# Second norm's subtract and scale on GpSimd, and the routing two steps later, in a gated cross-attention and mixture-of-experts kernel

## The chip, the cores and the metric

The kernel runs on one core of one Trainium2 chip. The metric is the device time of one execution in microseconds. The kernel before was run three times: 4606.91, 4611.73 and 4616.03 us, with a median of 4611.73 us. The profiled execution took 4608.01 us by itself; its span, from the first instruction to the last, is 4606.3 us.

## The reference, cut to what matters

```python
# x, ctx: (16, 512, 512) f32; 16 heads of 32 channels; 8 experts, top 2, hidden size 1024
x = x + tanh(g_xattn) * attention(layernorm(x), ctx, ctx, w_q, b_q, ..., w_o, b_o)      # x1
h = layernorm(x)                                                                       # x2, the second norm
scores = softmax(h @ gate_w.T); top_scores, sel = top_k(scores, 2)
y = grouped_swiglu(h sorted by expert, counts, w1, w2, w3)       # silu(h @ w1) * (h @ w3) @ w2
out = scatter_add(y * top_scores)
x = x + tanh(g_ffn) * out
```

layernorm is (v - mean) / sqrt(var + 1e-5) over the 512 channels, without weights. The change concerns only the second norm, (x1 - mean) * rstd, and the time at which its result is transposed and routed.

## The kernel before, in words

The program has three stages in a row. `project_qkv` makes Q, K and V for the 16 batches. `attend_and_route` computes the attention, and on the way the output projection, the residual, the second norm, the expert choice and the storing of the rows in expert order. `run_experts` runs the tiles of the experts and adds their rows to the output. The change touches the middle stage only.

`attend_and_route` keeps every operation in an order written out by hand. Each engine runs `slot(b, h)` for 16 heads h of each batch b, and each slot has four steps kb (blocks of 128 rows), so there are 64 steps in a batch. Step n means head n // 4, kb n % 4; the constants `..._AT` say with `divmod(n, KB)` in which step a side job runs. In each step the following happens.

- TensorE runs a smax matmul (scores of the head four ahead, L946) into one of two PSUM buffers `smax_ps`, and an st matmul (transposed scores of the head two back, L954) into one of two buffers `st_ps`. In the fourth step of each head it runs eight pv matmuls (probabilities times values, L989).
- VectorE reduces each smax block to its row maxima (`m_cols`, L795). The smax matmul of step n has to wait until the reduce of step n - 2 is done, as there are two buffers (`max_done`).
- ScalarE makes the exponentials of each st block (L722). The st matmul of step n waits for the exponential of step n - 2. ScalarE also stages the pv result (L730, first step of an odd head).

The side jobs of the batch before (c = b - 1) are put between these, in each engine's own order, behind the step's reduce on VectorE, behind the step's exponential on ScalarE and behind the step's matmuls on TensorE:

- out projection in steps 27 to 42, residual and row statistics (L827, L829) in steps 31, 35, 39, 43;
- `moments` on VectorE in step 44 (L835 to L843), seven operations on 128x4 elements, and then on GpSimd the power -1/2 (L688);
- `norm2` on VectorE in steps 45 and 46, two operations each on 128x512 elements (L851), which wait for the power (`rstd2_ready`) in step 45 and write `xr`;
- `turn_x2` on TensorE in steps 48 to 51: in each, four transposes (L1021) into one of two buffers `work_two`; the first waits for all four norms (`xn2_ready`), the third and fourth for a copy by ScalarE (`x2t_copy`, L750, in the same steps);
- `gate_logits` on TensorE in step 53 (L1027), VectorE's copy of the logits in step 55 (L814), `turn_logits` on TensorE in step 56 (L1033; it waits for that copy), `route_scores` on VectorE in step 57 (L873, L875), the exponential of the gate on ScalarE in step 58 (L746), and `route_mask` on VectorE in step 59 (L883 to L905): nineteen dependent operations on 128x32 elements or fewer, and the first waits for that exponential;
- `rank` on TensorE in step 3 and `route_slots` on VectorE in step 5 of the next batch, and then eight indirect stores by GpSimd.

GpSimd also multiplies the heads' outputs by the reciprocals of their sums (L681, an odd head's last step), makes the low part of that product (L685, behind ScalarE's `ot_hi`, L741) and copies V (L673). SyncE's queue stores x1 to DRAM at head 12 (L622), which waits for `xn2_ready`; in the same slot it then places the row maxima (L596) and spreads the reciprocals (L603, L606).

The loop runs with attention beside the side jobs for b = 1 to 15. The side jobs of the last batch, at b = 16, run alone in the tail of the stage.

Of the kernel before, what the change touches and what calls it, by code (L numbers as in the profile page):

```python
# [18 lines left out]
ALU = mybir.AluOpType  # L19
# [308 lines left out]
def attend_and_route(nc, x, q_parts, k_parts, v_raw, recip_dram, wo_t, bv, bo, gates, gate_w_t, consts, x1_rows,  # L328
# [8 lines left out]
    B, S, D = x.shape  # L337
# [3 lines left out]
    KB = S // P  # L341
    TT = S // P
    KT = D // P
# [7 lines left out]
    with ExitStack() as ctx:  # L351
# [42 lines left out]
        x1 = x_res  # L394
# [3 lines left out]
        small = sb("small", [P, 8, TT])  # L398
        neg_half = sb("neg_half2", [P, TT])
        xr = sb("xr", [P, TT, RW])  # L400
# [28 lines left out]
        group_begun = sem("group_begun")  # L429
# [14 lines left out]
        rstd2_ready = sem("rstd2_ready")  # L444
        xn2_ready = sem("xn2_ready")
# [12 lines left out]
        rows_stored = sem("rows_stored")  # L458
# [15 lines left out]
        def at_least(eng, semaphore, value):  # L474

            if not (isinstance(value, int) and value <= 0):
                eng.wait_ge(semaphore, value)
# [10 lines left out]
        def past_first(b):  # L488

            return not isinstance(b, int) or b >= 2  # L490
# [18 lines left out]

        PROJECT_AT = [divmod(27 + 4 * t + g, KB) for t in range(TT) for g in range(NG)]  # L510
        RESIDUAL_AT = [divmod(31 + 4 * t, KB) for t in range(TT)]
        MOMENTS_AT, *NORM_AT = [divmod(44 + n, KB) for n in range(3)]
        TURN_AT = [divmod(48 + k, KB) for k in range(KT)]
        X2T_AT = [divmod(48 + k, KB) for k in range(KT)]
        LOGITS_AT = divmod(53, KB)
        TAKE_LOGITS_AT, TURN_LOGITS_AT, SCORES_AT, EXP_AT, MASK_AT = [divmod(55 + n, KB) for n in range(5)]

        RANK_AT, SLOTS_AT = (0, 3), (1, 1)

# [129 lines left out]
        @block.gpsimd  # L649
        def _(pool):  # L650
            pool.memset(neg_half[:], -0.5).then_inc(const_ready, 1)
            pool.memset(zero_rows, 0.0).then_inc(const_set, 1)

            pool.wait_ge(const_ready, 1)
            pool.wait_ge(const_set, 1)
            pool.memset(f32(kst[SK:SK + 1, :, :]), 1.0).then_inc(const_ready, 1)
            pool.wait_ge(const_ready, 2)
            for i in range(2):
                pool.memset(v_ones[i][:], 1.0).then_inc(const_ready, 1)
            pool.wait_ge(const_ready, 4)  # L660

            def slot(b, h):
                first, tail = isinstance(b, int) and b <= 0, isinstance(b, int) and (b >= B or b < 0)
                c = b - 1
                n = h // GH - 2
                G = NG * b + n
                if h in (1, 6) and not tail:

                    i = h // 6
                    pool.wait_ge(v_loaded, 16 * (2 * b + i + 1))  # L670
                    at_least(pool, pair_done, PAIRS * b - PAIRS // 2 * (1 - i))
                    pool.sem_inc(v_begun, 1)
                    pool.tensor_copy(v_ones[i][:, :, :, 0:HD], v_in[:].rearrange("p k (h c) -> p k h c", c=HD)).then_inc(v_ready[i], 1)  # L673
                for kb in range(KB):
                    if group_exists(b, n):
                        if h % GH == 1 and kb == 3:
                            part = n % 2
                            group_stacked(pool, o_stacked, 32, G)
                            pool.wait_ge(recip_spread[part], 16 * groups_of_parity(b, n))
                            at_least(pool, ot_lo_ready, G)  # L680
                            pool.tensor_tensor(o_t[:], o_pack[:, part, :], recip_rows[:, part, :], ALU.mult).then_inc(o_norm_ready, 1)  # L681
                        if h % GH == 3 and kb == 0:
                            g = (h // GH - 2) % NG
                            pool.wait_ge(ot_hi_ready, G + 1)
                            pool.tensor_tensor(ot_lo[:, g, :], o_t[:], f32(ot_hi[:, g, :]), ALU.subtract).then_inc(ot_lo_ready, 1)  # L685
                    if (h, kb) == MOMENTS_AT and not first:
                        pool.wait_ge(var_eps2_ready, b)
                        pool.tensor_tensor(small[:, 7, :], small[:, 6, :], neg_half[:], ALU.pow).then_inc(rstd2_ready, 1)  # L688
                if 2 <= h < 2 + 2 * TT and past_first(b):
                    send_rows(b - 2, h - 2)  # L690

            def send_rows(c, n):

                if n == 0:
                    pool.wait_ge(slots_ready, c + 1)
                    pool.sem_inc(rows_sent, 1)
                pool.indirect_dma_start(rows, bass.IndirectOffsetOnAxis(slot_u[:, n // TT, n % TT:n % TT + 1], 0),
                                        xr[:, n % TT, :], None).then_inc(rows_stored, 16)

            run(pool, slot)  # L700
            for n in range(2 * TT):
                send_rows(B - 1, n)
# [52 lines left out]
        def _(dve):  # L755
# [30 lines left out]
            def slot(b, h):  # L786
                first, tail = isinstance(b, int) and b <= 0, isinstance(b, int) and (b >= B or b < 0)
                u, c = H * b + h, b - 1
                for kb in range(KB):
                    if head_exists(b, h + AHEAD):  # L790
                        n, j = divmod(h + AHEAD, GH)
# [4 lines left out]
                    if h % GH == 0 and kb == 1 and group_exists(b, h // GH - 2):  # L796

                        n = h // GH - 2
# [4 lines left out]
                    if not first:  # L803
                        if (h, kb) in RESIDUAL_AT:
                            residual(b, RESIDUAL_AT.index((h, kb)))
                        if (h, kb) == MOMENTS_AT:
                            moments(b)
                        if (h, kb) in NORM_AT:
                            n = 2 * NORM_AT.index((h, kb))
                            norm2(b, range(n, n + 2))  # L810
                        if (h, kb) == TAKE_LOGITS_AT:
                            dve.wait_ge(gated, b + 1)
                            at_least(dve, logits_turned, c)
                            dve.tensor_copy(logits_t[:], work_ps).then_inc(logits_t_ready, 1)  # L814
                        if (h, kb) == SCORES_AT:
                            route_scores(b)
                        if (h, kb) == MASK_AT:
                            route_mask(b)
# [12 lines left out]
            def moments(b):  # L831
# [9 lines left out]
                dve.tensor_scalar(small[:, 5], small[:, 2], 1.0 / D, EPS, ALU.mult, ALU.add).then_inc(ln_step, 1)  # L841
                dve.wait_ge(ln_step, LN_STEPS * b)
                dve.scalar_tensor_tensor(small[:, 6], small[:, 4], 0.25, small[:, 5], ALU.mult, ALU.add).then_inc(var_eps2_ready, 1)  # L843

            def norm2(b, blocks):
                if 0 in blocks:
                    dve.wait_ge(rstd2_ready, b)

                    at_least(dve, rows_stored, 2 * TT * 16 * (b - 1))
                for t in blocks:  # L850
                    dve.tensor_scalar(xr[:, t, 0:D], x1[:, t, :], small[:, 3, t:t + 1], small[:, 7, t:t + 1],  # L851
                                      ALU.subtract, ALU.mult).then_inc(xn2_ready, 1)

            def wide(ap):

# [71 lines left out]
        def _(pe):  # L927
# [8 lines left out]
            def slot(b, h):  # L936
                first, tail = isinstance(b, int) and b <= 0, isinstance(b, int) and (b >= B or b < 0)
                u, c = H * b + h, b - 1
                for kb in range(KB):
# [24 lines left out]
                    if not first:  # L964
                        if (h, kb) in PROJECT_AT:
                            n = PROJECT_AT.index((h, kb))
                            out_projection(b, n // NG, n % NG)
                        if (h, kb) in TURN_AT:
                            turn_x2(b, TURN_AT.index((h, kb)))
                        if (h, kb) == LOGITS_AT:  # L970
                            gate_logits(b)
# [478 lines left out]
```

## Time and profile before

| | us |
|---|---|
| runs, median (lowest to highest) | 4611.73 (4606.91 to 4616.03) |
| profiled execution | 4608.01 |
| its span | 4606.3 |
| TensorE matmul busy | 4392.1 (95%) |
| TensorE weight load busy | 3405.8 (74%) |
| VectorE busy | 2010.6 (44%) |
| ScalarE busy | 1527.2 (33%) |
| GpSimd busy | 696.3 (15%) |

All times in the profile are microseconds from the start of the span unless marked ns. PE is TensorE, PEld its weight load, DVE VectorE, ACT ScalarE, POOL GpSimd and SP SyncE. Matmuls are pipelined, so that a matmul of 512 columns shows 0.4 or 0.5 us while the next one starts some 0.23 us later: distances between starts are read for TensorE, not durations. The middle stage lies between about 610 and 2169 us.

### The profile page before, as it was taken

Reading aid. Unit: us, or ns where it says so; the run is one execution under the profiler, and the core shown is the slowest. Engines: PE = TensorE matmul, PEld = TensorE weight load, DVE = VectorE, ACT = ScalarE, POOL = GpSimd, SP = SyncE. Lnnn points to the kernel's source line nnn. Section 1 sums busy time; section 2 is a strip of 40 time slices with the busy share of each in tenths; the row PEclk is TensorE's granted clock in tenths of the full one; section 3 lists DMA queues with packets and bytes.
Section 4 is the critical chain, followed back from the end, with each engine's and each line's share of the span. In section 5 each row is a group of like instructions: output and inputs, shape, how many; then the busy total and the mean of one; then the engine's idle time right before and its main releaser. Section 6 shows DMA issues by size and latency. Waiting matters only on the chain.

```text
span 4606.3 us, 73277 instructions
## 1 busy us (share of the span) xinstructions
PE 4392.1 (95%) x25418; PEld 3405.8 (74%) x25419; DVE 2010.6 (44%) x3935; ACT 1527.2 (33%) x2992; POOL 696.3 (15%) x542
## 2 busy tenths in 40 slices
PE   8999979999999999994999999999999999999999
PEld 7878834444444444442899999999999999999998
DVE  5555446666666666662323223233232232423322
ACT  2222224544444444441323223232232232323222
POOL 0000011222222222222102011102020020200100
PEclk9999979999999999996999999999999999999999
DMA  6666654544454455533212111213122131211111
GB/s 214 197 202 209 199 153 130 152 148 151 149 150 148 139 152 151 151 112 129 91 37 87 27 36 32 82 32 91 27 78 46 27 89 34 87 30 39 27 29 31
DMA packets 266601, 471.39 MB, mean 102 GB/s; under 512 B 47175, under 2 KB 67015, under 8 KB 266568
## 3 DMA queue, kind: packets, MB, share of 16 engines
q1 hardware_dynamic: 223528, 349.86, 25.9%
q0 software_dynamic: 43040, 121.13, 10.1%
q8 instruction: 16, 0.26, 0.0%
q14 instruction: 17, 0.14, 0.0%
HBM read 276.23 MB, written 176.82 MB: 98 GB/s over the span
## 4 chain that ended last, share of the span: by engine, by line
PE 52%; DMA 0%; DVE 0%; issue 0%; SPq 0%; ACT 0%; POOL 0%; ACTq 0%; POOLq 0%; DVEq 0%
PE up_ps L1365 11%; PE up_ps L1367 11%; PE up_ps L1366 11%; PE down_ps L1379 6%; PE down_ps L1381 6%; PE down_ps L1380 6%; PE turn_m_ps L1349 1%; DMA rows<-pad 0%; DMA xg<-rows 0%; DMA ident_m<-in_ident_dram 0%; POOL out_dram L1205 0%; DVE up_lo L1307 0%; ACT L1247 0%; ACT up_hi L1247 0%; SPq L1168 0%
## 5 line engine op out<-in xcount | busy, mean ns | idle before, releaser
L1365 PE MATMUL up_ps<-xt_hi,up_hi 128*128 128x256 f32 x4416 | 1237.4, 280 | 5.5 <-DVE up_lo L1307 5.5
L1367 PE MATMUL up_ps<-xt_lo,up_hi 128*128 128x256 f32 x4416 | 1233.0, 279 | 0.0
L1366 PE MATMUL up_ps<-xt_hi,up_lo 128*128 128x256 f32 x4416 | 1232.7, 279 | 0.0
L795 DVE TENSOR_REDUCE m_cols<-smax_ps 128x1 f32<-128x512 f32 x1024 | 671.9, 682 | 498.5 <-PE smax_ps L946 496.2
L1365 PEld LDWEIGHTS up_ps<-xt_hi,up_hi 128*128 128x128 f32 x4416 | 829.5, 188 | 9.1 <-issue 5.9
L1367 PEld LDWEIGHTS up_ps<-xt_lo,up_hi 128*128 128x128 f32 x4416 | 830.9, 188 | 0.0
L1366 PEld LDWEIGHTS up_ps<-xt_hi,up_lo 128*128 128x128 f32 x4416 | 826.7, 187 | 3.2
L722 ACT ACTIVATE p_exp<-st_ps 128x512 f32<-128x512 f32 x1024 | 593.0, 598 | 705.3 <-PE st_ps L954 694.4
L1326 DVE TENSOR_TENSOR h_raw<-gated_half,up_ps 128x256 f32<-128x256 f32 x552 | 232.2, 421 | 1119.3 <-ACT gated_half L1266 1119.2
L946 PE MATMUL smax_ps<-kst,qst 96*128 96x512 f32 x1024 | 477.8, 467 | 79.0 <-DVE m_cols L795 67.5
L1266 ACT ACTIVATE gated_half<-up_ps 128x256 f32<-128x256 f32 x552 | 211.5, 383 | 946.0 <-PE up_ps L1367 944.9
L1205 POOL DMA_INDIRECT out_dram<-y,id_u x138 | 214.4, 1554 | 2027.5 <-DVE y L1316 1988.8
L989 PE MATMUL pv_ps<-p_exp,v_ones 128*64 128x512 f32 x2048 | 516.6, 627 | 0.0
L946 PEld LDWEIGHTS smax_ps<-kst,qst 96*128 96x128 f32 x1024 | 197.5, 193 | 369.3 <-DVE m_cols L795 248.9
L1379 PE MATMUL down_ps<-down_hi,h_hi 128*128 128x512 f32 x1104 | 441.1, 400 | 0.0
L1381 PE MATMUL down_ps<-down_lo,h_hi 128*128 128x512 f32 x1104 | 435.2, 394 | 0.0
L1380 PE MATMUL down_ps<-down_hi,h_lo 128*128 128x512 f32 x1104 | 435.1, 394 | 0.0
L954 PE MATMUL st_ps<-qst,kst 97*128 97x512 f32 x1024 | 420.3, 411 | 5.5 <-ACT p_exp L722 4.5
L1266 ACT ACT_TABLE_LOAD x69 | 88.5, 1283 | 775.1 <-PE up_ps L1367 775.0
L1316 DVE TENSOR_SCALAR y<-down_ps,id_weight 128x512 f32<-128x512 f32 x140 | 104.3, 749 | 505.1 <-PE down_ps L1381 505.1
L989 PEld LDWEIGHTS pv_ps<-p_exp,v_ones 128*64 128x64 f32 x2048 | 128.3, 140 | 247.0 <-issue 237.1
L1321 DVE TENSOR_TENSOR h_lo<-h_raw,h_hi 128x256 fp32r<-128x256 f32 x552 | 281.0, 509 | 11.4 <-ACT h_hi L1261 0.4
(176 smaller groups left out, 5095.3 us busy)
## 6 DMA issues: line engine op xcount, KB each, us to landing
xg<-rows SPq DMA_DIRECT2D x70, 512.0 KB, 4.0
qst<-q_parts SPq DMA_DIRECT2D x128, 256.0 KB, 3.9
kst<-k_parts SPq DMA_DIRECT2D x128, 256.0 KB, 3.8
up_raw<-in_w_dram POOLq DMA_DIRECT2D x32, 1024.0 KB, 7.0
ctx_raw<-in_ctx_t_dram SPq DMA_DIRECT2D x16, 1024.0 KB, 6.8
x_tok<-in_x_dram SPq DMA_DIRECT2D x16, 1024.0 KB, 9.3
k_parts<-kst_hi SPq DMA_DIRECT2D x64, 256.0 KB, 6.2
k_parts<-kst_lo SPq DMA_DIRECT2D x64, 256.0 KB, 5.8
```

The source lines that it names most:

```text
L722: act.activation(p_exp[:, (h - 2) // 2 % 2, h % 2, kb, :], st_ps[:, kb % 2, :], ACT.Exp, scale=SCALE).then_inc(exp_done, 1)
L795: dve.tensor_reduce(m_cols[:, n % 2, KB * j + kb:KB * j + kb + 1], smax_ps[:, kb % 2, :], AX_X, ALU.max).then_inc(max_done, 1)
L946: pe.matmul(smax_ps[:, kb % 2, :], qst[0:SK, hf, blk], kst[0:SK, hf, :], start=True, stop=True).then_inc(smax_done, 1)
L954: pe.matmul(st_ps[:, kb % 2, :], kst[0:SK + 1, hw, blk], qst[0:SK + 1, hw, :], start=True, stop=True).then_inc(st_done, 1)
L989: last = pe.matmul(pv_ps[2 * HD * t:2 * HD * t + 2 * HD, :], v_ones[half][:, kb, hv + t, :], p_exp[:, par, t, kb, :], start=(kb == 0), sto ...
L1266: act.activation(gated_half[:, m % 2, :], up_ps[:, m % RING, 0, :], ACT.Silu).then_inc(silu_ready, 1)
L1365: pe.matmul(out, up_hi[:, w, k, cols], xt_hi[:, k, :], start=(k == 0), stop=False)
L1366: pe.matmul(out, up_lo[:, w, k, cols], xt_hi[:, k, :], start=False, stop=False)
L1367: last = pe.matmul(out, up_hi[:, w, k, cols], xt_lo[:, k, :], start=False, stop=(k == KT - 1))
L1379: pe.matmul(down_ps[:, t, :], h_hi[:, m, tok], down_hi[:, m, :], start=(m == 0), stop=False)
L1380: pe.matmul(down_ps[:, t, :], h_lo[:, m, tok], down_hi[:, m, :], start=False, stop=False)
L1381: last = pe.matmul(down_ps[:, t, :], h_hi[:, m, tok], down_lo[:, m, :], start=False, stop=(m == MB - 1))
```

## The change

The four subtract-and-scale operations leave VectorE and run on GpSimd, directly behind its power, in step 44. GpSimd has taken over the waits that stood ahead of them. The transposes move from steps 48-51 to 50-53, the gate logits from 53 to 55, and the five routing steps from 55-59 to 57-61. `rank` and `route_slots` stay in steps 3 and 5 of the next batch.

```diff
-        MOMENTS_AT, *NORM_AT = [divmod(44 + n, KB) for n in range(3)]
-        TURN_AT = [divmod(48 + k, KB) for k in range(KT)]
-        X2T_AT = [divmod(48 + k, KB) for k in range(KT)]
-        LOGITS_AT = divmod(53, KB)
-        TAKE_LOGITS_AT, TURN_LOGITS_AT, SCORES_AT, EXP_AT, MASK_AT = [divmod(55 + n, KB) for n in range(5)]
+        MOMENTS_AT = divmod(44, KB)
+        TURN_AT = [divmod(50 + k, KB) for k in range(KT)]
+        X2T_AT = [divmod(50 + k, KB) for k in range(KT)]
+        LOGITS_AT = divmod(55, KB)
+        TAKE_LOGITS_AT, TURN_LOGITS_AT, SCORES_AT, EXP_AT, MASK_AT = [divmod(57 + n, KB) for n in range(5)]
...
                     if (h, kb) == MOMENTS_AT and not first:
                         pool.wait_ge(var_eps2_ready, b)
                         pool.tensor_tensor(small[:, 7, :], small[:, 6, :], neg_half[:], ALU.pow).then_inc(rstd2_ready, 1)
+                        pool.wait_ge(rstd2_ready, b)
+                        pool.sem_inc(group_begun, 1)
+                        at_least(pool, rows_stored, 2 * TT * 16 * (b - 1))
+                        pool.sem_inc(group_begun, 1)
+                        for t in range(TT):
+                            pool.tensor_scalar(xr[:, t, 0:D], x1[:, t, :], small[:, 3, t:t + 1], small[:, 7, t:t + 1],
+                                               ALU.subtract, ALU.mult).then_inc(xn2_ready, 1)
...
-                        if (h, kb) in NORM_AT:
-                            n = 2 * NORM_AT.index((h, kb))
-                            norm2(b, range(n, n + 2))
...
-            def norm2(b, blocks):
-                if 0 in blocks:
-                    dve.wait_ge(rstd2_ready, b)
-
-                    at_least(dve, rows_stored, 2 * TT * 16 * (b - 1))
-                for t in blocks:
-                    dve.tensor_scalar(xr[:, t, 0:D], x1[:, t, :], small[:, 3, t:t + 1], small[:, 7, t:t + 1],
-                                      ALU.subtract, ALU.mult).then_inc(xn2_ready, 1)
```

## Rows read from the trace of the kernel before

**Rows 1.** The page: the granted clock of TensorE in 40 slices, tenths.

```profile
PEclk9999979999999999996999999999999999999999
```

**Rows 2.** Waits from 860 to 2050 us: who for whom, total us, times, longest.

```profile
PE smax_ps L946 <- DVE m_cols L795: 59.6, 26, 4.0
```

**Rows 3.** Timeline, a batch's steps 45 to 48: start, us, engine, line, operation, [idle before].

```profile
1234.70 0.69 DVE L795 TENSOR_REDUCE m_cols<-smax_ps 128x1 f32<-128x512 f32 x1
1234.85 1.04 POOL L688 TENSOR_TENSOR small<-small,neg_half 128x4 f32<-128x4 f32 x1 [1.36 <-DVE small L843]
...
1237.98 0.50 PE L946 MATMUL smax_ps<-kst,qst 96*128 96x512 f32 x1
```

**Rows 4.** Timeline, steps 48 to 56 of the same batch.

```profile
1238.59 0.66 PE L1021 MATMUL work_ps<-cst,xr 128*128 128x128 f32 x4
...
1241.76 0.60 SPq L596 DMA_DIRECT2D qst<-m_rows  x1
...
1244.07 0.48 PE L946 MATMUL smax_ps<-kst,qst 96*128 96x512 f32 x1
...
1245.19 1.07 PE L1027 MATMUL work_ps<-wo_raw,gw_wide 128*32 128x512 f32 x8
...
1247.93 0.68 DVE L814 COPY logits_t<-work_ps 128x512 f32<-128x512 f32 x1
...
1249.18 0.50 PE L946 MATMUL smax_ps<-kst,qst 96*128 96x512 f32 x1
...
1249.75 0.95 PE L1033 MATMUL work_ps<-pick_logits,logits_t 128*128 128x8 f32 x8
```

**Rows 5.** Timeline, step 59 of the same batch to step 0 of the next.

```profile
1253.20 0.17 DVE L883 TENSOR_REDUCE r<-rt 128x4 f32<-128x32 f32 x1
...
1253.77 1.27 POOL L685 TENSOR_TENSOR ot_lo<-o_t,ot_hi 128x512 fp32r<-128x512 f32 x1 [0.94 <-ACT ot_hi L741]
...
1254.06 1.03 DVE L888 TENSOR_TENSOR rt<-rt,r 128x32 f32<-128x32 f32 x1
1254.34 0.50 PE L946 MATMUL smax_ps<-kst,qst 96*128 96x512 f32 x1
...
1254.99 1.03 POOL L673 COPY v_ones<-v_in 128x1024 f32<-128x1024 f32 x1
...
1256.08 0.60 ACT L722 ACTIVATE p_exp<-st_ps 128x512 f32<-128x512 f32 x1
...
1258.70 1.29 DVE L795 TENSOR_REDUCE m_cols<-smax_ps 128x1 f32<-128x512 f32 x2
...
1259.45 0.80 PE L946 MATMUL smax_ps<-kst,qst 96*128 96x512 f32 x1 [3.92 <-DVE m_cols L795]
...
1264.98 0.50 PE L946 MATMUL smax_ps<-kst,qst 96*128 96x512 f32 x1
```

**Rows 6.** Timeline, TensorE in steps 60, 62 and 0 one batch later.

```profile
1348.16 0.50 PE L946 MATMUL smax_ps<-kst,qst 96*128 96x512 f32 x1
...
1353.17 0.50 PE L946 MATMUL smax_ps<-kst,qst 96*128 96x512 f32 x1 [3.80 <-DVE m_cols L795]
...
1357.80 0.50 PE L946 MATMUL smax_ps<-kst,qst 96*128 96x512 f32 x1
```

**Rows 7.** Timeline, a head without side jobs: its reduces and the next head's smax.

```profile
1279.51 2.57 DVE L795 TENSOR_REDUCE m_cols<-smax_ps 128x1 f32<-128x512 f32 x4 [1.84 <-PE smax_ps L946]
...
1283.68 0.50 PE L946 MATMUL smax_ps<-kst,qst 96*128 96x512 f32 x1
```

**Rows 8.** Durations (ns: min/median/max) of the norm on VectorE and of GpSimd's copy of V.

```profile
L851 DVE TENSOR_SCALAR xr<-x_res,small x64: 534/540/547, 770.8 to 2140.4; 128x512 f32<-128x512 f32 x64
...
L673 POOL COPY v_ones<-v_in x32: 1029/1038/1053, 634.8 to 2040.8; 128x1024 f32<-128x1024 f32 x32
```

**Rows 9.** Timeline, the tail of the stage: first and last operation of the mask.

```profile
2150.86 0.19 DVE L883 TENSOR_REDUCE r<-rt 128x4 f32<-128x32 f32 x1 [0.29 <-ACT rt L746]
...
2154.67 0.17 DVE L905 TENSOR_SCALAR tok_id<-tok_id 128x4 f32<-128x4 f32 x1
```

## The prediction

> **What bounds the kernel now.** I read the page's slices first: the granted clock has a 9 in nearly every slice of the middle stage and never a 10 [rows 1], so something makes TensorE's clock fall for a moment there again and again. The second view is the list of waits over thirteen batches. What holds a matmul of TensorE is above all VectorE's reduce of the row maxima: 59.6 us, the longest wait 4.0 us [rows 2]. The third is the timeline of one batch, to see which of these waits are long. Two places stand out. One is small: around the moments the smax matmuls come late by half a microsecond. The other is head 15: VectorE starts the routing mask at 1253.20 and is back at its reduces only at 1258.70; TensorE stands idle for 3.92 us, until 1259.45, and comes back on the lower clock: its smax matmul shows 0.80 us where others show 0.50 [rows 5]. That repeats in each of the 15 batches that have attention beside the side jobs; in the next batch the wait is 3.80 us [rows 6]. Head 15 takes 1264.98 - 1254.34 = 10.64 us in one and 1357.80 - 1348.16 = 9.64 in the other [rows 5, 6], mean 10.14; a head without side jobs takes some 4.7 (its smax 0.54 ahead of 1279.51, the next head's at 1283.68 [rows 7]). So the place that decides is the mask, which the change moves by two steps.
>
> **The change part by part.** I place the new steps on the batch of rows 3 to 5, with these units: a step's smax and st are 0.47 us of matmul; VectorE's reduces come every 0.65 us (four in 2.57, the first 0.54 after the head's first smax [rows 7]); pv with its surroundings makes the fourth step of a plain head 2.52.
>
> *Norms off VectorE, steps 44 to 48.* Gone are four operations of 0.54 us [rows 8], 2.0 us of VectorE. What they delayed is the reduces of steps 46 and 47. But smax 47 waited for the reduce of 1234.70, which stood behind the moments, and these stay; pv 47 follows, and smax 48, at 1237.98, needs only the reduce of step 46, which was done by then in either order [rows 3]. Head 11 thus keeps its length: 0.
>
> *Norms on GpSimd.* The power ends at 1235.89 [rows 3]; behind it stand four operations of length c. No tensor_scalar on GpSimd is in the trace. From below, c is not under 0.52 us, half of its copy of twice the columns; from above I take 1.27, its operation with two inputs on 128x512 (L685) [rows 5, 8]. One tensor input makes it like the copy, two operations and two per-partition scalars make it dearer; I take 0.80. The Trainium skill speaks against the change here: in "GPSIMD Engine Reference", section "8. Key points", VectorE is about twice as fast for elementwise work. By that, as an estimate from VectorE's 0.54 us, c is 1.08, inside my bounds, and the sum would be 9 us higher (0.5 us of wait in each batch, 1.1 in the tail). Behind these four on GpSimd's queue there is nothing until L681 in step 55, fifteen microseconds later, so nobody else waits. SyncE's store of x1 waits for them too, and behind it on that queue stand the row maxima, sent at 1241.76 before [rows 4], and perhaps 1 us earlier now, and then the reciprocals. With c = 0.8 the norms end at 1239.1, so nothing is held; with c = 1.27, at 1241.0, the maxima are held for a few tenths, and they are used two heads later. If they were later than that by some 4 us, TensorE would wait for them at head 14.
>
> *Transposes and logits, heads 12 and 13.* Four transposes are 0.60 to 0.66 us of TensorE, the logits 1.07 [rows 4]. Moving them between heads changes no total: head 12 loses two transposes and head 13 gets two, and the logits stay in head 13, now behind pv. Step by step: smax 49 at +0.57, the transpose of the maxima, smax 50 at +1.27 (reduce 48), the first transpose of x2 could start at +1.75 = 1239.73, smax 51 at +2.4, then pv and the second transpose in 2.9: head 12 is 5.3 (was 1244.07 - 1237.98 = 6.09). Head 13: 1.05 + 1.05 + 0.55 + 2.42 + 1.07 = 6.15 (was 5.11) [rows 4]. Sum +0.27 us. The first transpose waits for GpSimd only if 4c is over 1239.73 - 1235.89 = 3.84 us, c over 0.96. At c = 1.27 the wait is 1.3 us.
>
> *Logits turned, head 14.* The copy of the logits stood in step 55, behind which TensorE had its pv matmuls, so the wait of the turn in step 56 was hidden. Now copy and turn are in steps 57 and 58 with only two steps' matmuls between: copy behind reduce 57, +1.83 to +2.5; the turn, ready from about +1.75, waits until +2.6; it takes 0.95 [rows 4]; then smax 59 at +3.55 and the pv step, 2.5. Head 14 becomes 6.05 where it was 1254.34 - 1249.18 = 5.16 [rows 4, 5]: +0.9 us.
>
> *The mask, head 15.* Before, it stood behind reduce 59. Its wait for TensorE was covered from 1253.20 only by what was left of pv 59 and two steps, until about 1255.5. Now it stands behind reduce 61. TensorE then still has smax 62 and 63, st 62 and 63, and the whole pv of step 63 before smax 64 needs a later reduce. On head 15's own clock: reduces 60 and 61 end at +1.83; the gate's exponential takes the place that exponential 61 had on ScalarE, at +1.74 (1256.08 - 1254.34 [rows 5]), and ends at about +2.0; the mask starts at +2.03. Two prices for it: in the tail it takes 2154.84 - 2150.86 = 3.98 us [rows 9]; in the batch it took 1258.70 - 1253.20 = 5.50, because its operations L888 and L889 lasted 1.03 and 0.94 us in place of 0.19 [rows 5]. L888 ended just after GpSimd's L685 (1255.04), L889 just after its copy L673 (1256.02). The Trainium skill has that as a rule: in "SBUF — State Buffer", section "SBUF: two separate sides", a VectorE instruction with two SBUF inputs and a GpSimd instruction that reads SBUF take turns on a shared pair of ports, for a whole instruction. The trace agrees. In the new order L685 still follows ScalarE's `ot_hi` of step 59, 0.57 us ahead of smax 60 (1253.77 against 1254.34 [rows 5]); with smax 60 at 1255.5 it and the copy behind it run from 1254.9 to 1257.2, while the mask starts at 1237.98 + 5.3 + 6.15 + 6.05 + 2.03 = 1257.5: they no longer meet, and I take 3.98. Then the mask ends at +6.0, reduce 62 at +6.65, smax 64 starts at +6.7. TensorE, free at +5.1 (st 63 waits for exponential 61, delayed by the gate's), waits 1.6 us in place of 3.9. I take no loss of clock behind a wait so much shorter. Head 15: 6.7 for 10.14, -3.44 us. If the meeting with GpSimd stays, 8.2.
>
> *Next batch.* rank needs the mask in step 3; it is ready before smax 64. 0.
>
> **Sum.** 0.27 + 0.9 - 3.44 = -2.27 us a batch, times 15 = -34. The tail is serial and the steps cost nothing, but four norms of 0.8 stand for four of 0.54 [rows 8], and one engine hands over to another once less: +1. So -33 us: 4608.0 - 33 = 4575 for the profiled execution, and 4611.7 - 33 = 4579 for the median of the runs.
>
> **The rivals.** *A, GpSimd's operation costs as its two-input form.* c = 1.27: 15 x 1.3 + 1.9 = +21 on the forecast, 4600, still faster. For it: c is unmeasured, and the power on four columns already takes 1.04 us [rows 3]. *B, GpSimd is slow enough to turn the sign.* The place is the first transpose, the price 4(c - 0.96) a batch; it decides from c = 0.96 + 2.27 / 4 = 1.53. At c = 2 TensorE waits 4.2 us, as long as it did for the mask, and would lose its clock again, about 1 us: -2.27 + 4.2 + 1 = +2.9, times 15, plus 5 in the tail: 4660. Against it: no GpSimd row on 512 or 1024 columns is much over 1.27. *C, the mask's wait only moves.* The mask moves, and what covers it is no longer than before: the meeting with GpSimd stays (my margin is 0.3 us, 1257.2 against 1257.5) and the clock falls again. Then head 15 is 8.2 + 1.0 = 9.2, a gain of 0.9, and the 1.17 of heads 12 to 14 outweigh it: +0.2 a batch, 4616, slower by a hair. It decides once head 15 is over 8.97 us. *D, only the meeting stays, not the clock fall*: 4579 + 15 x 1.5 = 4601.
>
> **How the numbers follow.** Forecast 0.52, own range 4562 to 4595; A 0.12; D 0.10; C 0.16; B 0.10. Within 0.2% is 9 us to either side of 4611.7, about what a measurement here can tell from no change. C is spread around its 4616, a good half of it, and a little of A and D, in that band: 0.13. Slower: B and the other part of C, 0.17. Faster: 0.70. The range goes from 4560 (c below 0.8, and some slack in head 14) to 4618, which takes in A, D and C and leaves out B.
>
> **What would show it.** Right: L851's successor on GpSimd at 0.6 to 0.95 us; the first transpose around 1.7 us behind smax 48, without a wait; a wait of about 1 us at the turned logits; L888 and L889 at 0.19; the wait before smax 64 under 2.5 us, and slices of the clock at full. Wrong: a wait of L1021 for GpSimd of over a microsecond (A, B), L888 near 1 us (C, D), smax 64 at 0.80 us behind its wait in each batch (C), or a new wait somewhere in steps 0 to 5.

## The result: slower by 2.3%, and the profile after

The changed kernel takes 4717.35 us, the median of four runs (4715.19 to 4718.35), where the kernel before took 4609.99 beside it: a ratio of 1.0231, 95% interval 1.0213 to 1.0248. The forecast was 4579 us with a range up to 4618. What came is rival B, GpSimd slow enough to turn the sign, to which the prediction gave one chance in ten, and dearer than that rival's own figure of 4660 us.

The page of the kernel after: its span, the busy times, and the granted clock in 40 slices.

```profile
span 4714.9 us, 73309 instructions
...
PE 4436.8 (94%) x25418; PEld 3416.3 (72%) x25419; DVE 1955.6 (41%) x3871; ACT 1527.2 (32%) x2992; POOL 829.4 (18%) x606
...
PEclk9999979999999999998699999999999999999999
```

The clock line has a 9 in every slice between the first and the last of the middle stage, as in [rows 1], so tenths of a slice do not show what follows; single stretches do. GpSimd's 133 us more for 64 operations is the first hint. The operation itself, from the view of one line (ns: min/median/max):

```profile
L694 POOL TENSOR_SCALAR xr<-x_res,small x64: 2062/2070/2089, 772.1 to 2246.9; 128x512 f32<-128x512 f32 x64
```

It takes 2.07 us, where VectorE took 0.54 for the same block [rows 8]. The waits from 860 to 2050 us, in the kernel after (for whom, total us, times, longest):

```profile
PE work_ps L1016 <- POOL xr L694: 54.0, 12, 4.5
PE smax_ps L941 <- DVE m_cols L802: 29.2, 24, 1.8
...
PE work_ps L1028 <- DVE logits_t L818: 5.5, 12, 0.5
```

The second line answers [rows 2]: the wait for the mask has gone from 4.0 to 1.8 us, as forecast. The first line is the new wait, 4.5 us in every batch, and the third the small one of the turned logits. The timeline of one batch of the kernel after, head 12 (it answers [rows 3, 4]; start, us, engine, line, operation, [idle before]):

```profile
1270.79 1.04 POOL L688 TENSOR_TENSOR small<-small,neg_half 128x4 f32<-128x4 f32 x1 [1.36 <-DVE small L847]
1272.23 8.25 POOL L694 TENSOR_SCALAR xr<-x_res,small 128x512 f32<-128x512 f32 x4 [0.39 <-POOL small L688]
...
1273.94 0.50 PE L941 MATMUL smax_ps<-kst,qst 96*128 96x512 f32 x1
...
1275.65 0.40 PE L949 MATMUL st_ps<-qst,kst 97*128 97x512 f32 x1
...
1280.53 1.11 PE L1016 MATMUL work_ps<-cst,xr 128*128 128x128 f32 x4 [4.48 <-POOL xr L694]
1281.30 0.78 PE L941 MATMUL smax_ps<-kst,qst 96*128 96x512 f32 x1
...
1282.43 2.88 PE L984 MATMUL pv_ps<-p_exp,v_ones 128*64 128x512 f32 x8
...
1285.66 0.48 PE L941 MATMUL smax_ps<-kst,qst 96*128 96x512 f32 x1
```

TensorE reaches the first transpose at about 1276.0 and stands until 1280.53, when the fourth norm is done. Behind the wait a smax matmul shows 0.78 us in place of 0.48: the clock has fallen. Head 12 lasts 1285.66 - 1273.94 = 11.7 us; it was 6.1. Head 15 and the mask in the same batch (it answers [rows 5]):

```profile
1297.74 0.50 PE L941 MATMUL smax_ps<-kst,qst 96*128 96x512 f32 x1
...
1299.75 0.18 DVE L878 TENSOR_REDUCE r<-rt 128x4 f32<-128x32 f32 x1 [0.18 <-ACT rt L753]
...
1300.62 0.19 DVE L883 TENSOR_TENSOR rt<-rt,r 128x32 f32<-128x32 f32 x1
...
1303.65 2.86 DVE L802 TENSOR_REDUCE m_cols<-smax_ps 128x1 f32<-128x512 f32 x4
1304.39 0.50 PE L941 MATMUL smax_ps<-kst,qst 96*128 96x512 f32 x1 [1.78 <-DVE m_cols L802]
```

The mask starts 2.0 us into head 15, takes 3.9 us, the operation that had lasted 1.03 us lasts 0.19, and head 15 is 1304.39 - 1297.74 = 6.65 us.

To put the gains and losses side by side, this table gives the length of each head, from the start of its first smax matmul to the next head's, in us, as the mean of 13 batches of the profiled execution of each kernel. Heads 1 to 6 and 8 to 11 differ by less than 0.1 us in all but one of them (with the mask in three parts, the last row, head 3 is 6.42 in place of 4.96). The forecast row has the prediction's lengths for heads 12 to 15 and leaves the others as before.

| kernel | head 0 | head 7 | head 12 | head 13 | head 14 | head 15 | batch |
|---|---|---|---|---|---|---|---|
| before | 4.89 | 7.75 | 6.06 | 5.11 | 5.17 | 10.30 | 93.20 |
| forecast for after | 4.9 | 7.75 | 5.3 | 6.15 | 6.05 | 6.7 | 90.8 |
| after | 5.58 | 8.29 | 12.12 | 6.19 | 6.85 | 6.70 | 99.71 |
| steps only | 6.00 | 8.57 | 5.64 | 6.18 | 6.43 | 6.74 | 93.57 |
| norms only | 5.08 | 8.07 | 14.42 | 5.11 | 5.17 | 10.71 | 102.43 |
| two norms on GpSimd | 5.26 | 8.46 | 6.28 | 6.18 | 6.26 | 6.69 | 93.02 |
| three norms on GpSimd | 4.84 | 8.66 | 10.28 | 6.19 | 6.92 | 6.66 | 97.44 |
| copy in place of the norms | 5.36 | 8.15 | 5.22 | 6.18 | 7.00 | 6.86 | 92.71 |
| later still | 7.41 | 8.15 | 4.50 | 6.35 | 6.04 | 6.17 | 92.71 |
| mask at 61 | 5.64 | 8.56 | 6.07 | 5.11 | 5.17 | 6.45 | 90.89 |
| mask in two parts | 6.42 | 8.63 | 6.06 | 5.11 | 5.17 | 4.70 | 90.12 |
| mask in three parts | 4.58 | 8.01 | 6.07 | 5.11 | 5.17 | 4.70 | 89.08 |

Fifteen times 99.71 - 93.20 is 98 us. In the tail the stretch from the power to the mask's first operation grows as well. The kernel after:

```profile
2239.39 1.04 POOL L688 TENSOR_TENSOR small<-small,neg_half 128x4 f32<-128x4 f32 x1 [11.37 <-DVE small L847]
2240.75 8.25 POOL L694 TENSOR_SCALAR xr<-x_res,small 128x512 f32<-128x512 f32 x4 [0.33 <-POOL small L688]
...
2258.89 0.19 DVE L878 TENSOR_REDUCE r<-rt 128x4 f32<-128x32 f32 x1 [0.30 <-ACT rt L753]
```

That is 19.5 us, where before the power began at 2137.98 and the mask at 2150.86 [rows 9], 12.9 us: 6.6 more. Together 105 us, against 109 between the two spans.

### The profile page after: what moved, and what is told of

Its sections match the earlier page's. It is cut to its first block, busy times and chain, and to the rows that moved or that the text cites. A ratio compares the mean times of both kernels' runs of the same rounds, so it can differ in the third digit from the quotient of the medians.

```text
span 4714.9 us, 73309 instructions
## 1 busy us (share of the span) xinstructions
PE 4436.8 (94%) x25418; PEld 3416.3 (72%) x25419; DVE 1955.6 (41%) x3871; ACT 1527.2 (32%) x2992; POOL 829.4 (18%) x606
## 4 chain that ended last, share of the span: by engine, by line
PE 51%; DMA 0%; DVE 0%; issue 0%; SPq 0%; ACT 0%; POOL 0%; ACTq 0%; POOLq 0%; DVEq 0%
PE up_ps L1360 11%; PE up_ps L1362 11%; PE up_ps L1361 11%; PE down_ps L1374 5%; PE down_ps L1376 5%; PE down_ps L1375 5%; PE turn_m_ps L1344 1%; DMA rows<-pad 0%; DMA xg<-rows 0%; DMA ident_m<-in_ident_dram 0%; POOL out_dram L1200 0%; DVE up_lo L1302 0%; ACT L1242 0%; ACT up_hi L1242 0%; SPq L1163 0%
## 5 line engine op out<-in xcount | busy, mean ns | idle before, releaser
L984 PE MATMUL pv_ps<-p_exp,v_ones 128*64 128x512 f32 x2048 | 537.7, 649 | 0.0
```

Source lines behind the costliest of these rows:

```text
L984: last = pe.matmul(pv_ps[2 * HD * t:2 * HD * t + 2 * HD, :], v_ones[half][:, kb, hv + t, :], p_exp[:, par, t, kb, :], start=(kb == 0), sto ...
```

## The experiments

The theory to be tested, T: the two halves of the change act apart. The steps gain by the mask; the norms lose by 2.07 us an operation, as a wait of TensorE, and by the clock behind that wait. Against it stand that the moved steps lose too (R), and that GpSimd's work slows others by itself (P).

**The steps only.** The kernel before with the new step numbers; the norms stay on VectorE.

```diff
-        TURN_AT = [divmod(48 + k, KB) for k in range(KT)]        # X2T_AT alike
-        LOGITS_AT = divmod(53, KB)
-        ..., MASK_AT = [divmod(55 + n, KB) for n in range(5)]
+        TURN_AT = [divmod(50 + k, KB) for k in range(KT)]
+        LOGITS_AT = divmod(55, KB)
+        ..., MASK_AT = [divmod(57 + n, KB) for n in range(5)]
```

> Only the steps move (transposes 50-53, logits 55, routing 57-61); the four norms stay on VectorE in steps 45 and 46. Theory T (the loss is the wait of the first transpose for four GpSimd norms of 2.07 us and the clock it costs; the moved steps by themselves win): heads 12 to 15 last 5.3, 6.2, 5.9 and 6.7 us without a wait for the norms, the wait before smax 64 is 1.8 us, and the kernel takes 4576 to 4585 us, 25 to 34 under the kernel before. Rival R (the moved steps lose something too, such as the turned logits' wait, the clock behind two short waits, or the mask running into the next batch): 4605 us or more.

Measured: 4603.87 us over ten runs (4595.39 to 4610.68), before 4613.86 beside it, ratio 0.9977, interval 0.9967 to 0.9986. That is a gain of 10 us, not of 25 to 34. It is 1 us under R's figure and 19 over T's: R is right in the main about this half. (The profiled execution, whose heads stand in the table, was the slowest of the ten, 4610.68 us, so its batch of 93.57 us shows no gain.) The heads show where the rest went. Heads 13 and 15 are at the lengths that were worked out; head 12 is 0.3 us over its figure, head 14 0.5, head 0 is 1.1 longer than before and head 7 0.8. In head 12 the norms, which stay on VectorE here, hold up its reduces, and the last smax matmul waits for one:

```profile
1240.91 0.50 PE L946 MATMUL smax_ps<-kst,qst 96*128 96x512 f32 x1 [0.67 <-DVE m_cols L795]
```

Head 0 is explained by single batches. Two waits of the same length, in two batches of this kernel:

```profile
1079.93 0.50 PE L946 MATMUL smax_ps<-kst,qst 96*128 96x512 f32 x1 [1.78 <-DVE m_cols L795]
...
1080.60 0.73 PE L946 MATMUL smax_ps<-kst,qst 96*128 96x512 f32 x1
...
1083.60 3.68 PE L989 MATMUL pv_ps<-p_exp,v_ones 128*64 128x512 f32 x8
...
1176.66 0.50 PE L946 MATMUL smax_ps<-kst,qst 96*128 96x512 f32 x1 [1.78 <-DVE m_cols L795]
...
1177.26 0.50 PE L946 MATMUL smax_ps<-kst,qst 96*128 96x512 f32 x1
```

Behind the first the matmuls show 0.73 us and the eight pv matmuls 3.68, and head 0 lasts 7.65 us; behind the second they stay at 0.50 and it lasts 4.87. The mean granted clock is 0.55 in the first of these two heads and 1.00 in the second. So the clock falls behind a wait of 1.78 us in some batches and not in others. It did in head 0 of six of thirteen here; what decides it is not shown.

**The norms only.** The kernel after with the old step numbers.

```diff
-        TURN_AT = [divmod(50 + k, KB) for k in range(KT)]        # and the others, two steps back
+        TURN_AT = [divmod(48 + k, KB) for k in range(KT)]
```

> Only the norms move to GpSimd; the steps stay at 48-51, 53 and 55-59. T: the norms end some 8.7 us behind the power, the first transpose in step 48 waits 5.6 us in each batch, the clock falls behind it, and the wait for the mask in head 15 stays near 3.9 us: 15 x (5.6 + 2 to 4) + 6 in the tail, 4730 to 4760 us. Rival R: with the steps as before, the time is that of before plus the wait alone or less, under 4700 us.

Measured: 4750.0 us (4746.67 to 4751.53), ratio 1.0293, interval 1.0276 to 1.0310. T holds. The waits from 860 to 2050 us:

```profile
PE work_ps L1016 <- POOL xr L694: 70.4, 12, 5.9
PE smax_ps L941 <- DVE m_cols L802: 54.9, 24, 3.9
```

Both long waits stand in each batch. The norms on GpSimd thus cost 136 us by themselves, and the two later steps give some 30 of them back (the change costs 107 us, each against the kernel before that was run beside it).

**Two norms on GpSimd, two on VectorE**, with the new steps.

```diff
-                        for t in range(TT):
+                        for t in range(2):
                             pool.tensor_scalar(xr[:, t, 0:D], ...)
+                        if (h, kb) == divmod(45, KB):       # on VectorE
+                            dve.wait_ge(rstd2_ready, b)
+                            at_least(dve, rows_stored, 2 * TT * 16 * (b - 1))
+                            for t in range(2, TT):
+                                dve.tensor_scalar(xr[:, t, 0:D], ...)
```

> The steps as in the kernel after; two of the four norm blocks on GpSimd, two on VectorE in step 45. T: GpSimd is ready 0.35 + 4.15 us behind the power, 0.7 us later than the first transpose could start, no fall of the clock: 4585 to 4595 us. Rival P (VectorE's norm and GpSimd's take turns on shared ports): VectorE's two norms last up to 2.1 us each in place of 0.54, the reduces behind them come late, and the time is 4600 us or more.

Measured: 4610.38 us over ten runs (4603.24 to 4624.96), ratio 1.0000, interval 0.9989 to 1.0011. By time it lies in P's range (4600 or more) and above T's 4595, but not by P's cause as it was put: VectorE's norms stay at 0.545 us. It is GpSimd that is held up instead, while they run beside it:

```profile
1242.33 4.60 POOL L694 TENSOR_SCALAR xr<-x_res,small 128x512 f32<-128x512 f32 x2 [0.39 <-POOL small L688]
...
1246.98 0.66 PE L1022 MATMUL work_ps<-cst,xr 128*128 128x128 f32 x4 [0.85 <-POOL xr L694]
```

Two operations last 4.60 us where alone they would last 4.15. The wait is 0.85 us where 0.7 was expected, and the clock stays up in head 12 in all thirteen batches: head 12 is 6.28. What is above T is once more in heads 0, 7 and 14.

**Three norms on GpSimd, one on VectorE**: the same edit with 3 for 2.

> The steps as in the kernel after; three norm blocks on GpSimd, one on VectorE. Between the run with two (wait of the first transpose 0.85 us, the kernel about as fast as before) and the kernel after (4.5 us, 4717 us). GpSimd is ready some 6.7 us behind the power, the wait is 2.7 to 2.9 us. If the cost is the wait alone: 4610 + 15 x 1.95 + 2 = 4641 us. If each wait of that length also costs the clock as in the kernel after (head 12 there is 12.1 us, of which 5.6 is work and 4.5 the wait, so 2 us are the clock, and more in head 14 and head 0): 4655 to 4675 us.

Measured: 4679.06 us (4673.39 to 4691.92), ratio 1.0152, interval 1.0133 to 1.0171. It lies just above the dearer of the two ways. The wait, from 860 to 2050 us:

```profile
PE work_ps L1022 <- POOL xr L694: 33.8, 13, 2.6
```

With this there are four lengths of the same wait, and from head 12 of each what the clock adds in the mean. Head 12's work is 5.3 us (6.06 with the old steps). At 0.85 us of wait it lasts 6.28: 0.1 added. At 2.60 us, 10.28: 2.4 added. At 4.5 us, 12.12: 2.3 added. At 5.9 us, 14.42: 2.5 added. From 2.6 us on the clock falls in head 12 of every batch, and the mean price does not grow with the wait. But it is a mean of unlike batches. With the wait of 2.6 us, head 12 lasts 9.5 to 9.7 us in six batches and 10.6 to 11.0 in seven, so 1.7 or 3.0 us are added. One of each (columns: stretch, its length, busy times, clock, DMA share, GB/s):

```profile
1451.70:1461.24 9.54, 6.89 (x28) 3.41 (x26) 3.37 (x5) 3.02 (x6) 4.65 (x3) 0.82 0.77 247
1742.32:1753.26 10.94, 8.28 (x28) 3.80 (x26) 3.37 (x5) 3.02 (x6) 4.66 (x3) 0.69 0.71 215
```

**Forms of the operation on GpSimd.** The kernel before with six more operations behind the power, on constant data and into a scratch tile.

```diff
+                        for n, (dst, a, s1, s2, op2) in enumerate((
+                                (probe[:], src, m, r, ALU.mult), (probe[:, 0:D // 2], half, m, r, ALU.mult),
+                                (probe[:], src, m, None, None), (probe[:], src, 0.5, 2.0, ALU.mult),
+                                (probe[:, 0:D // 2], half, 0.5, 2.0, ALU.mult), (probe[:], src, None, None, None))):
...
+                            if s1 is None:
+                                pool.tensor_copy(dst, a).then_inc(probed, 1)
```

> The kernel before, with six more operations on GpSimd behind the power, on constant data and into a scratch tile, to measure forms: subtract and multiply with two per-partition scalars on 512 and on 256 columns, subtract alone with a per-partition scalar on 512, subtract and multiply with immediate numbers on 512 and on 256, and a copy of 512. T1 (the cost is per element and per operation): 2.07, 1.1, about 1.2, 2.0, 1.1 and 0.6 us. T2 (the pointer scalars cost): the immediate form takes under 1.2 us on 512 columns. In both, these nine microseconds lie in GpSimd's idle time, so the kernel's time stays within 10 us of the kernel before; a time over 4630 us would say that a busy GpSimd slows others by itself.

Measured: 4613.23 us in a single run, against 4613.86 (4605.71 to 4617.35) for the kernel before. So nine more microseconds of GpSimd in its idle time cost little, and P falls as the cause of the 107 us. They are not quite free: head 12 lasts 6.40 us in place of 6.06, too little to see in one run's time. GpSimd in one batch:

```profile
1236.16 2.07 POOL L705 TENSOR_SCALAR probe<-wo_hi,gate 128x512 f32<-128x512 f32 x1
1238.45 1.65 POOL L705 TENSOR_SCALAR probe<-wo_hi,gate 128x256 f32<-128x256 f32 x1 [0.21 <-POOL probe L705]
1240.30 1.57 POOL L703 TENSOR_SCALAR probe<-wo_hi,gate 128x512 f32<-128x512 f32 x1 [0.21 <-POOL probe L705]
1242.06 1.93 POOL L705 TENSOR_SCALAR probe<-wo_hi 128x512 f32<-128x512 f32 x1 [0.20 <-POOL probe L703]
1244.19 1.07 POOL L705 TENSOR_SCALAR probe<-wo_hi 128x256 f32<-128x256 f32 x1 [0.20 <-POOL probe L705]
1245.43 0.61 POOL L701 COPY probe<-wo_hi 128x512 f32<-128x512 f32 x1 [0.17 <-POOL probe L705]
```

In order: both operations with per-partition scalars 2.07 us, on half the columns 1.65; subtract alone 1.57; both with numbers 1.93, on half the columns 1.07; copy 0.61. T2 falls, as scalars in a tile cost only 0.14 us more than numbers. T1 is right in the main: between 256 and 512 columns the form with numbers grows by 0.86 us. But subtract alone was expected at 1.2: the first of the two operations is the dear one, 0.96 us over the copy, and the second adds 0.50. The 1.65 us of the second row is no clean figure, as VectorE's second pair of norms ran beside it. The first pair ran beside the first row and was held:

```profile
1236.27 1.38 DVE L868 TENSOR_SCALAR xr<-x_res,small 128x512 f32<-128x512 f32 x2 [0.62 <-POOL small L691]
```

Two norms took 1.38 us, where two next to an idle GpSimd take 1.0. They end at 1237.65, before GpSimd's operation does at 1238.23, so they did not wait for all of it.

**The steps moved further.** All norms on GpSimd; transposes in 53 to 56, logits in 57, the rest in 59 to 63.

```diff
-        TURN_AT = [divmod(50 + k, KB) for k in range(KT)]
-        LOGITS_AT = divmod(55, KB)
-        ..., MASK_AT = [divmod(57 + n, KB) for n in range(5)]
+        TURN_AT = [divmod(53 + k, KB) for k in range(KT)]
+        LOGITS_AT = divmod(57, KB)
+        ..., MASK_AT = [divmod(n, KB) for n in (59, 60, 61, 62, 63)]
```

> All four norms on GpSimd, as in the kernel after, but the transposes three steps later still (53 to 56), logits in 57, and the routing in 59 to 63. T: the first transpose waits less than 0.5 us for GpSimd, the mask in step 63 is covered but for 1.4 us in the next head, heads 12 to 15 are 4.9, 6.6, 6.3 and 5.2 us, the tail is 6 us longer: 4580 to 4600 us. If GpSimd's slow norms cost more than the wait of the first transpose (x1's store and what stands behind it on SyncE's queue, shared ports): 4630 us or more.

Measured: 4610.85 us over ten runs (4607.39 to 4616.93), ratio 1.0002, interval 0.9992 to 1.0012. Between the two theories. What TensorE still waits for the slow norms is 0.9 us a batch (11.8 us in 13 batches), where T had under 0.5; the loss of the change is gone by moving the reader away from the writer. T's figures for heads 12 to 14 come out within 0.4 us, but head 15 is 6.17 us for 5.2, and head 0, with a wait of up to 2.5 us behind the mask and the clock behind that in six of thirteen batches, is 7.41 us. These two take the gain.

**The mask alone, two steps later**; all else as in the kernel before.

```diff
-        TAKE_LOGITS_AT, TURN_LOGITS_AT, SCORES_AT, EXP_AT, MASK_AT = [divmod(55 + n, KB) for n in range(5)]
+        TAKE_LOGITS_AT, TURN_LOGITS_AT, SCORES_AT, EXP_AT = [divmod(55 + n, KB) for n in range(4)]
+        MASK_AT = divmod(61, KB)
```

> The kernel before with only the mask moved, from step 59 to 61; norms on VectorE, transposes and logits where they were. T: heads 12 to 14 keep 6.1, 5.1 and 5.2 us, head 15 falls from 10.3 to about 6.5, the wait before the next batch's first smax is some 1.8 us, and behind it the clock falls in a part of the batches, as in the run with all steps moved (about 1 us a batch): 4565 to 4585 us. Rival R (what the mask gains comes back in head 7, at the out projection that waits for the last group's outputs, because the cores of that wait are transfers which don't get shorter): 4595 us or more, with head 7 at 8.5 us or more.

Measured: 4572.49 us (4569.98 to 4576.59), ratio 0.9912, interval 0.9895 to 0.9928. T holds in time and in heads 12 to 15. R's sign is there too, head 7 at 8.56: 0.8 us a batch, or 12 us, come back there, but they don't eat the gain. This is the part of the change that pays.

**The mask in two parts**, four operations in step 59 and fifteen in step 63.

```diff
+        MASK_AT, MASK_REST_AT = divmod(59, KB), divmod(63, KB)
...
+                        if (h, kb) == MASK_REST_AT:
+                            route_mask(b, 1)
```

> The kernel before with the mask in two parts: its first four operations in step 59, the other fifteen in step 63. T: the first part ends before reduce 60 can start; the second, 3.2 us, is covered by the pv matmuls and two smax matmuls; head 15 is 4.7 us, head 0 one microsecond longer than before, so 4.6 us a batch are gained: 4540 to 4560 us, and the clock hardly falls in this stage. Rival R (as for the mask at 61): heads 15 and 0 are as said, but head 7 is longer by over 1 us, and the time is over 4575 us.

Measured: 4565.92 us (4564.86 to 4567.67), ratio 0.9899, interval 0.9883 to 0.9916. The wait is 1.3 us where 1 was expected, and head 15 is 4.70. The time is 6 us above T's bound. Per batch 3.1 us are gained of the 4.6 expected: head 7 is 0.9 us longer than before, as R has it, though short of R's one microsecond and 4575 us, and head 0 is 0.5 over its figure. The latter is the 0.3 us more of wait, and the clock, which falls in head 0 of four of the thirteen batches; TensorE in one of them:

```profile
1246.52 0.51 PE L952 MATMUL smax_ps<-kst,qst 96*128 96x512 f32 x1 [1.30 <-DVE m_cols L796]
...
1247.45 0.40 PE L960 MATMUL st_ps<-qst,kst 97*128 97x512 f32 x1
1247.78 3.48 PE L995 MATMUL pv_ps<-p_exp,v_ones 128*64 128x512 f32 x8
```

**The mask in three parts.** The last seven operations in step 3 of the next batch; rank in step 4 and the slots in step 7.

```diff
-        RANK_AT, SLOTS_AT = (0, 3), (1, 1)
+        RANK_AT, SLOTS_AT = (1, 0), (1, 3)
+        MASK_END_AT = divmod(3, KB)                   # route_mask(b - 1, 2) on VectorE
```

> The kernel before with the mask in three parts: four operations in step 59, eight in step 63, the last seven in step 3 of the next batch, with rank in step 4 and the slots in step 7 in place of 3 and 5. T (what is lost behind a short wait of TensorE is the wait and, in some batches, the clock): the wait of 1.3 us in head 0 is gone, head 0 is back at 4.9 to 5.2 us from 6.4, and the kernel takes 4540 to 4550 us. Rival R (head 7's wait for the output projection's inputs grows by what is gained): the time stays at 4560 us or more.

Measured: 4551.46 us (4550.03 to 4552.26), where before took 4606.47 beside it, ratio 0.9882, interval 0.9865 to 0.9898. That is 1.5 us above T's range and well under R's 4560. Head 0 is at 4.58, so T is right about the wait, but head 3 grew from 4.96 to 6.42, which T had not foreseen. ScalarE, GpSimd and TensorE in head 3 of one batch:

```profile
1163.10 1.27 POOL L683 TENSOR_TENSOR o_t<-o_pack,recip_rows 128x512 f32<-128x512 f32 x1 [16.53 <-DMA o_pack<-staged]
...
1164.49 0.63 ACT L743 ACTIVATE ot_hi<-o_t 128x512 fp32r<-128x512 f32 x1 [2.81 <-POOL o_t L683]
...
1165.65 0.50 PE L969 MATMUL st_ps<-qst,kst 97*128 97x512 f32 x1 [1.02 <-ACT p_exp L724]
```

The chain is this: GpSimd's product waits for a transfer, ScalarE's `ot_hi` waits for the product, ScalarE's exponential stands behind `ot_hi`, and the st matmul waits for the exponential. In the kernel before and from the second of the thirteen batches on, `ot_hi` starts 1.3 us ahead of head 3 and waits for nothing; here it starts 0.8 to 1.6 us into it. The heads ahead have become shorter and the transfers have not, which is R's cause in another head. The clock then falls in head 3 of five of these twelve batches; in the first it did so before as well. It is the fastest kernel of this study, 55 us under the kernel before.

**A copy in place of GpSimd's norm**, in the kernel after.

```diff
-                            pool.tensor_scalar(xr[:, t, 0:D], x1[:, t, :], small[:, 3, t:t + 1], small[:, 7, t:t + 1],
-                                               ALU.subtract, ALU.mult).then_inc(xn2_ready, 1)
+                            pool.tensor_copy(xr[:, t, 0:D], x1[:, t, :]).then_inc(xn2_ready, 1)
```

> The kernel after with GpSimd's subtract and multiply replaced by its plain copy, 0.61 us by the probe; this leaves out the second norm (the choice of experts hardly changes, as a row's scale doesn't move its top two). It asks what the prediction would have been worth if only the length of GpSimd's operation had been right. Theory 1 (the length was the whole error): 4575 to 4583 us. Theory 2 (the length, and besides it the clock behind the waits of 0.9 and 1.8 us that the moved steps leave, and head 7): head 12 is 5.3 us without a wait, head 15 is 6.7, but heads 14, 0 and 7 are longer than in the sum, and the time is 4593 to 4604 us, a little under the run in which only the steps moved (4603.9).

Measured: 4560.82 us (4555.91 to 4566.16), before 4606.47 beside it. It has to be corrected: without the norm the choice of experts gave one tile less, 4352 matmuls of a form that has 64 per tile in place of 4416:

```profile
L1359 PE MATMUL up_ps<-xt_hi,up_hi x4352: 279/280/576, 2192.3 to 4540.9; 128*128 128x256 f32 x198
```

68 tiles in 2348.6 us are 34.5 us a tile, so the time to compare is 4595, some 11 us under the kernel before. Theory 2 holds: with the operation as short as I had thought, 0.61 for my 0.80, and head 12 at 5.22 without a wait, the change would have gained 11 us, not 33.

## Why the prediction was wrong, step by step

*What bounds the kernel.* Right. The mask's wait in head 15 was the one to gain from; moved by itself it gave 39 us (4572.49 against 4611.43). The head's length of 10.14 us was the mean of two batches; that of 13 is 10.30.

*Norms off VectorE, nothing gained.* Right for head 11, 5.21 us in both kernels. Once the steps are moved, though, it is worth some 0.4 us in head 12: 5.22 with the copy on GpSimd against 5.64 in the steps-only kernel. The sum has that in its 5.3 us for head 12, without naming it.

*Norms on GpSimd, c = 0.80, "from above I take 1.27".* This step failed, and it turned the sign. The measured length is 2.07 us. The bound was taken from rows that were not its kin: a copy, which does nothing to the numbers, and one operation on two tensors. It lacked the form that was to be added, and I let the nearest row stand as an end. The condition that followed from it, a wait if 4c is over 3.84 us, was right: 4 x 2.07 and the 0.35 us between power and norms give 8.63, less 3.84 is 4.8, and 4.5 were measured. I also weighed the rule of the Trainium skill in "GPSIMD Engine Reference", section "8. Key points", that VectorE is about twice as fast for elementwise work. By the trace it is 3.8 times for this form (2.07 against 0.54), 2.07 being nearly twice what the rule gave; the measurement decides.

*Transposes and logits, +0.27 us.* In the kernel with the copy, where no wait hides it, heads 12 and 13 sum to 11.40 against 11.17, +0.23. Right (the prediction's own terms add up to 0.25).

*Logits turned, +0.9 us.* The wait is there, 0.46 us of matmul and 0.9 of weight load, and undisturbed batches have head 14 at 5.90. But the mean is 6.85 because in some batches the clock falls right behind it. In the kernel after:

```profile
1095.25 1.06 PE L1028 MATMUL work_ps<-pick_logits,logits_t 128*128 128x8 f32 x8 [0.46 <-DVE logits_t L818]
...
1096.48 0.49 PE L949 MATMUL st_ps<-qst,kst 97*128 97x512 f32 x1
1096.90 3.49 PE L984 MATMUL pv_ps<-p_exp,v_ones 128*64 128x512 f32 x8
```

*The mask, head 15 from 10.14 to 6.7.* Right in each term: 6.70 measured, its start at +2.0, 3.9 us long, L883 at 0.19 us, a wait of 1.78 us for 1.6. The rule of the Trainium skill in "SBUF — State Buffer", section "SBUF: two separate sides", that a VectorE instruction with two SBUF inputs and a GpSimd instruction that reads SBUF take turns at shared ports, agrees with the pair of cases: 1.03 and 0.94 us beside GpSimd [rows 5], 0.19 away from it.

*"I take no loss of clock behind a wait so much shorter."* The second step that failed. Waits of 1.8 us, and of 0.9 before the turned logits, cost the clock in a part of the batches. In the kernel with the copy that is +0.95 in head 14, +0.5 in head 0, and it is most of the 22 us between the 33 forecast for the right c and the 11 measured.

*Rival B's price.* It put one microsecond for the clock behind a wait of 4.2 us. Head 12 alone pays 2.3, and heads 14, 0 and 7 are 0.8, 0.7 and 0.5 us over the sum. (2.3 - 1 + 0.8 + 0.7 + 0.5) x 15 is 50 us, and with a wait of 4.5 for 4.2 it is 4.5 more: from 4660 to about 4714, where 4717 was measured.

*Head 7.* The sum had no term for it. It grew by 0.3 to 0.9 us in every variant, also where only the mask was touched. The waits from 860 to 2050 us, before and with the mask at 61:

```profile
PE work_ps L1009 <- POOL ot_lo L685: 7.6, 11, 1.0
...
PE work_ps L1010 <- POOL ot_lo L686: 16.2, 12, 2.6
```

TensorE waits there for GpSimd's low part of the last group's output (L685), which hangs on transfers that write and read back the reciprocals. From that write's issue to the issue of the read took 3.14 us in the mean of 13 batches before, 3.45 in the kernel after and 3.61 with the mask at 61. With the norms alone it is 3.14 as before, and over half of head 7's 0.3 us comes from one batch, in which it lasted 10.6 us with the clock down. Why the write lands later was not tried; the cause of head 7's growth stays open.

## What to carry to other kernels

Before a side job goes to GpSimd, measure the very form there: its copy was 0.61 us for 512 columns and the subtract-and-multiply 2.07, and the reader's distance has to be counted by the latter; with the reader three steps further away (step 53 in place of 50), the same slow operation left a wait of 0.9 us in place of 4.5. A step list hides gains of its own: taken apart, one half of this change lost 136 us, and the mask's place alone gained 39. And a wait of TensorE is to be priced with the clock behind it: here, in head 12, 2.3 to 2.5 us in the mean on top of a wait of 2.6 to 5.9, and in some batches 1.3 to 2.8 behind one of 0.5 to 1.8.

## What the runs showed of the hardware that was not expected

GpSimd's arithmetic with scalars on 128x512 f32 is 1.57 us for one operation and 2.07 for two, and nearly as much (1.93) when the scalars are numbers instead of lying in a tile. Beside VectorE's norms, either engine was held for part of an operation and not for all of it: two of GpSimd's norms took 4.60 us for 4.15, and two of VectorE's 1.38 for 1.0. The granted clock in head 12 of one batch of the kernel after, and in a head 0 behind a wait of 1.78 us (columns: stretch, its length, busy times, clock, DMA share, GB/s):

```profile
1273.94:1285.66 11.72, 7.19 (x28) 3.50 (x26) 3.37 (x5) 3.02 (x6) 6.54 (x4) 0.71 0.65 202
...
1304.39:1312.04 7.65, 7.65 (x32) 3.27 (x32) 3.91 (x6) 2.54 (x5) 0.00 (x0) 0.55 0.76 225
```

In the second stretch TensorE is busy throughout, at a mean clock of 0.55, so for nearly all of it at 1.2 in place of 2.4 GHz, and a head that takes 4.9 us elsewhere takes 7.65: one short wait ahead of it cost 2.8 us, more than its own length.
